# Eight-core two-layer model, KDA attention phase: the first head pair's gate chain is put ahead of its convolutions, and two ScalarE/VectorE steps of the pair loop change places

## The diff under test

Before the loop the transfers of the gate's weights and constants are issued ahead of the convolution and projection weights, TensorE computes f1, beta's input and u before k, q, v and z, ScalarE and VectorE run the gate chain before and between the taps and convolutions, the pair's two constant tables come in another order (the first table is now the one of log and exp; one load fewer in all), and the constant masks are copied before the switch back to it. In the loop, `tap(m, 1)` stands ahead of the silu table's load on ScalarE, and on VectorE `keep_t64(n)` stands ahead of all of q's convolution instead of behind its first two instructions.

```diff
         def pair_weights(n):
             if n == 0:
-                for m in (2, 1, 0, 3):
+                for m in (1, 0, 2, 3):
                     sp.dma_start(w_proj[0][:, m, :, :], W["Wqkvg"][0, :, m]).then_inc(s_wfirst[m].sem, 16)
...
-            sp.dma_start(w_f2[n % 2][:, :], ...)
+                sp.dma_start(w_f2[n % 2][:, :], ...)
         sp.dma_start(xT[:, :, :], ...)
-        sp.dma_start(conv_w[:, :, :, :], W["conv"]).then_inc(s_cin.sem, 16)
-        pair_weights(0)
         sp.dma_start(w_f1[:, :, :], ...); sp.dma_start(w_beta[:, :, :], ...)
         for dst, src in ((alog, ...), (bg, ...), (dt_bias, ...), (onw, ...)): ...
+        sp.dma_start(w_f2[0][:, :], W["Wf2"][:, 0:PW]).then_inc(s_wfirst[4].sem, 16)
+        sp.dma_start(conv_w[:, :, :, :], W["conv"]).then_inc(s_cin.sem, 16)
+        pair_weights(0)
         sp.dma_start(T["table"][:, :], W["table"]).then_inc(s_table.sem, 16)
# TensorE
         pe.wait_ge(*s_in.at(0, 16))
-        for m in (2, 1, 0):
-            for e in range(HEADS):
-                project(0, m, e)
         pe.wait_ge(*s_gin.at(0, 32))
...
-        for m in (4, 3):
+        for m in (4, 1, 0, 2, 3):
             for e in range(HEADS):
                 project(0, m, e)
         pe.wait_ge(*s_table.at(0, 32))
-        keep_warm(pe, K, bank[7], 6)
+        keep_warm(pe, K, bank[7], 7)
# ScalarE
-        act.preload_act_table_set("exp_and_others")
-        act.wait_ge(*s_cin.at(0, 16))
-        for m in (2, 1, 0):
-            tap(0, m)
+        act.preload_act_table_set("natural_log_exp_and_others")
         act.wait_ge(*s_f1.at(0, 1))
         act.copy(f1T[:, :], BG[0][:, 0:TB]).then_inc(s_f1c.sem, 1)
+        act.wait_ge(*s_hin.at(0, 16 * 4))
+        act.activation(alog[:, :], alog[:, :], ACT.Exp).then_inc(s_alog.sem, 1)
+        act.wait_ge(*s_cin.at(0, 16))
+        act.wait_ge(*s_head.at(0, 3))
+        exp_u(0); softplus(0); tap(0, 1); tap(0, 0); decay(0); tap(0, 2)
+        act.preload_act_table_set("silu_and_others")
         act.wait_ge(*s_f1.at(0, 2))
         act.activation(beta[:, :, :], ..., ACT.Tanh, scale=0.5).then_inc(s_bt.sem, 1)
-        act.wait_ge(*s_hin.at(0, 16 * 4))
-        act.activation(alog[:, :], alog[:, :], ACT.Exp).then_inc(s_alog.sem, 1)
-        act.wait_ge(*s_head.at(0, 3))
+        silu(0, 1); silu_z(0); silu(0, 0); silu(0, 2); q_square(0)
+        block_masks()
         act.preload_act_table_set("natural_log_exp_and_others")
-        exp_u(0); softplus(0); decay(0)
-        act.preload_act_table_set("silu_and_others")
-        silu_z(0); silu(0, 2); silu(0, 1); silu(0, 0); q_square(0)
-        act.preload_act_table_set("natural_log_exp_and_others")
-        act.wait_ge(*s_table.at(0, 32))
-        block_masks(); k_norms(0)
+        k_norms(0)
...
-            turned_k(n); exp_u(m); softplus(m); tap(m, 2); decay(m)
+            turned_k(n); exp_u(m); softplus(m); tap(m, 2); decay(m); tap(m, 1)
             act.preload_act_table_set("silu_and_others")
-            tap(m, 1); keep_x64(n); tap(m, 0); silu(m, 2); place_u64(n); silu(m, 1)
+            keep_x64(n); tap(m, 0); silu(m, 2); place_u64(n); silu(m, 1)
# VectorE
-        for m in (2, 1, 0):
-            convs(0, m, range(1, KC))
         ... (head_c from dt_bias and alog)
+        dve.wait_ge(*s_head.at(0, 3))
+        clamp_u(0); excess_u(0)
+        for m in (1, 0, 2):
+            convs(0, m, range(1, KC))
         dve.wait_ge(*s_bt.at(0, 1))
         ... (beta)
-        dve.wait_ge(*s_head.at(0, 3))
         dve.wait_ge(*s_beta.at(0, 1))
-        clamp_u(0); excess_u(0)
...
-            convs(m, 2, (1, 2, 3)); keep_t32(n); turn(n, U32, s_t32, s_u32); convs(m, 1, (1, 2, 3)); convs(m, 0, (1,)); keep_t64(n)
-            convs(m, 0, (2, 3))
+            convs(m, 2, (1, 2, 3)); keep_t32(n); turn(n, U32, s_t32, s_u32); convs(m, 1, (1, 2, 3)); keep_t64(n)
+            convs(m, 0, (1, 2, 3))
             levels(m, n)
```

More of the change, by code:

```diff
@@ L193, in pair_weights @@
                 sp.dma_start(w_proj[n % 2][:, :, :, :], W["Wqkvg"][n]).then_inc(s_wproj[n % 2].sem, 16)
-            sp.dma_start(w_f2[n % 2][:, :], W["Wf2"][:, n * PW:(n + 1) * PW]).then_inc((s_wproj[n % 2] if n else s_wfirst[4]).sem, 16)
+                sp.dma_start(w_f2[n % 2][:, :], W["Wf2"][:, n * PW:(n + 1) * PW]).then_inc(s_wproj[n % 2].sem, 16)
         sp.dma_start(xT[:, :, :], W["xT"].rearrange("(k p) t -> p k t", p=P)).then_inc(s_in.sem, 16)
-        sp.dma_start(conv_w[:, :, :, :], W["conv"]).then_inc(s_cin.sem, 16)
-        pair_weights(0)
         sp.dma_start(w_f1[:, :, :], W["Wf1"].rearrange("(k p) e -> p k e", p=P)).then_inc(s_gin.sem, 16)
```

## The program it belongs to

```python
q = l2norm(silu(conv4(x @ Wq))); k = l2norm(silu(conv4(x @ Wk))); v = silu(conv4(x @ Wv))
beta = sigmoid(x @ Wb)
g = -exp(A_log) * softplus(x @ Wf1 @ Wf2 + dt_bias);  gexp = exp(g)      # the gate chain
def step(S, (q_t, k_t, v_t, ge_t, b_t)):                                # over 256 tokens
    S = S * ge_t[..., None]
    upd = (v_t - einsum('bhk,bhkv->bhv', k_t, S)) * b_t[..., None]
    S = S + einsum('bhk,bhv->bhkv', k_t, upd)
    return S, einsum('bhk,bhkv->bhv', q_t, S) * Dk ** -0.5
o = rmsnorm(o) * o_norm_w * silu(x @ Wg + bg);  out = o @ Wo
# then: norm, MoE of 8 experts, norm, GQA, norm, MHA, MoE of 4 experts, norm
```

## Where the time went without the edit

| what | us |
|---|---|
| median of 3 runs (579.66, 581.92, 601.97) | 581.92 |
| the profiled execution's own time | 580.49 |
| its span on the slowest core, core 2 | 578.7 |
| spans of the eight cores | 566.8 to 578.7 |
| busy in the span: PE / PEld / DVE / ACT / POOL | 500.3 / 377.6 / 332.0 / 229.8 / 135.8 |
| busy in 0 to 30 us: PE / DVE / ACT / POOL | 19.89 / 10.82 / 12.49 / 4.67 |
| busy in 210 to 240 us (one pair of the loop): PE / DVE / ACT / POOL | 27.63 / 26.30 / 17.87 / 13.12 |

### Profiler output for the unedited kernel

The page is one execution under the profiler, slowest core; times in us unless marked ns, Lnnn a source line. Parts: engine busy times, 40 slices in busy tenths (PEclk is TensorE's granted clock), DMA queues, the critical chain, the costliest instruction groups (busy, mean ns, idle before and its releaser), DMA issues. The chain is left out here.

```text
span 578.7 us, 15080 instructions; the slowest of 8 cores (566.8 to 578.7 us)
## 1 busy us (share of the span) xinstructions
PE 500.3 (86%) x6082; PEld 377.6 (65%) x6082; DVE 332.0 (57%) x907; ACT 229.8 (40%) x570; POOL 135.8 (23%) x240
## 2 busy tenths in 40 slices
PE   6659897998989899987979999989969688888895
PEld 4547675766667666664648888864337577777563
DVE  1577888688888888984033222223125677766232
ACT  1636565473847464742222111113532223322421
POOL 1243544235262625351000000001003222222000
PEclk9958899899999999998989999999979899999998
DMA  6720202011020200043006533006950000000000
GB/s 156 227 98 4 84 3 100 6 29 75 3 104 2 102 3 22 3 127 114 1 2 218 200 127 109 1 0 224 316 186 2 0 2 0 2 1 1 0 2 18
DMA packets 24077, 38.70 MB, mean 67 GB/s; under 512 B 4420, under 2 KB 17480, under 8 KB 22344
## 3 DMA queue, kind: packets, MB, share of 16 engines
q1 hardware_dynamic: 24008, 37.73, 20.1%
HBM read 37.46 MB, written 0.26 MB: 65 GB/s over the span
## 5 line engine op out<-in xcount | busy, mean ns | idle before, releaser
L252 POOL TENSOR_TENSOR KQ<-KQ,tot 128x128 f32<-128x128 f32 (+1 forms) x112 | 60.1, 553 | 96.6 <-PE psum L361 72.1
L324 PE MATMUL psum<-xT,w_proj 128*128 128x256 f32 x256 | 67.5, 405 | 4.0 <-DMA w_proj<-in_Wqkvg 4.0
L1174 PE MATMUL psum<-xT,moe_w_in 128*128 128x256 f32 x288 | 64.3, 380 | 0.0
L813 DVE TENSOR_TENSOR KQP<-KQP,tot 128x256 f32<-128x256 f32 x96 | 52.3, 583 | 17.1 <-issue 14.1
L1174 PEld LDWEIGHTS psum<-xT,moe_w_in 128*128 128x128 f32 x288 | 54.4, 190 | 7.9 <-issue 0.7
L59 PE MATMUL psum<-table 128*128 128x384 f32 x122 | 49.3, 534 | 8.3 <-PEq L52 5.7
L324 PEld LDWEIGHTS psum<-xT,w_proj 128*128 128x128 f32 x256 | 47.4, 196 | 11.6 <-issue 4.7
L361 PE MATMUL psum<-KQP,KQ 128*32 128x32 f32 (+2 forms) x1472 | 38.7, 215 | 11.2 <-DVE KQP L813 4.3
L361 PEld LDWEIGHTS psum<-KQP,KQ 128*32 128x32 f32 (+1 forms) x1472 | 29.3, 119 | 29.2 <-DVE near L846 11.5
L1236 DVE TENSOR_TENSOR moe_hid<-moe_th,psum 128x256 f32<-128x256 f32 x32 | 13.4, 421 | 57.9 <-ACT moe_th L1212 57.9
L1576 POOL TENSOR_TENSOR mha_qk<-mha_turned,mha_crossed 128x256 f32<-128x256 f32 x32 | 23.2, 725 | 72.9 <-DVE mha_crossed L1633 72.9
(11 more groups left out here) (281 smaller groups left out, 986.9 us busy)
## 6 DMA issues: line engine op xcount, KB each, us to landing
w_proj<-in_Wqkvg SPq DMA_DIRECT2D x7, 1024.0 KB, 5.8
moe_w_in<-in_moe_gate SPq DMA_DIRECT2D x8, 512.0 KB, 4.5
moe_w_in<-in_moe_up SPq DMA_DIRECT2D x8, 512.0 KB, 6.0
moe_w_down<-in_moe_down SPq DMA_DIRECT2D x8, 512.0 KB, 6.2
w_out<-in_Wo SPq DMA_DIRECT2D x8, 256.0 KB, 3.7
mha_wq<-in_wq SPq DMA_DIRECT2D x1, 2048.0 KB, 9.5
mha_wk<-in_wk SPq DMA_DIRECT2D x1, 2048.0 KB, 15.8
mha_wv<-in_wv SPq DMA_DIRECT2D x1, 2048.0 KB, 22.2
```

Source lines behind the costliest of these rows:

```text
L252: pool.tensor_tensor(k, k, by, ALU.mult).then_inc(s_kr.sem, 1)
L324: ins = pe.matmul(head(bk, e), w_proj[n % 2][:, m, k, e * P:(e + 1) * P], xT[:, k, :], start=(k == 0), stop=(k == 1))
L813: dve.tensor_tensor(kq, kq, by, ALU.mult).then_inc(s_kq.sem, 1)
L1174: ins = pe.matmul(bank[i % IN][:, m * TB:(m + 1) * TB], w_in[s][:, m, k, f * P:(f + 1) * P], xT[:, k, :], start=(k == 0), stop=(k == 1))
```

## Measured

The kernel now needs 0.74% less time.

| | before | after |
|---|---|---|
| ratio, fast runs | 1 | 0.9926 (95%: 0.9898 to 0.9954) |
| median of 14 runs each | 590.75 us | 578.71 us |
| profiled execution, time / slowest core's span | 580.49 / 578.7 | 577.9 / 576.1 |
| spans of the eight cores, mean | 573.1 | 569.0 |
| first pair's diagonal product, mean of 8 cores | 31.7 us | 26.7 us |

In some runs here, and in most runs of the later experiments, a group of cores ran at a low granted clock, under the kernel before too; the ratio above leaves such slow runs out, and the experiments compare cores at a granted clock of 0.95 or more.

A forecast was written before the change was run, and what follows sets the result against it. Before the loop the first gram waits for silu of q behind the gate chain; in the loop VectorE carries the chain. Terms 5.5 + 2.5 = 8 us from about 581 gave 573.0 us, range 568.5 to 578.5.

The forecast's parts named there:

- The prologue: Ahead of the loop: gate's inputs first start the gram 5 us earlier, masks' copies free the diagonal product some 6; about 5.5 us.
- The loop: Pair loop, VectorE's chain: moving k's tap removes nearly all of a 3.0 us wait; with the earlier 64-block copy, 2.5 us.
- the removed wait for k's tap: Loop, before k's convolution: VectorE waits for a tap behind a 1.28 us table load, 3.0 us over seven pairs; nearly all goes.
- TensorE's wait for the 64-block's copy: Loop: the earlier copy takes away a 0.83 us TensorE wait, counted as room rather than time of its own.
- The time to the end moves by about 5.5 us, because the levels behind are the same work.: From the first pair to the end: the gain ahead of the loop, about 5.5 us, was to carry through unchanged levels.
- The rival that was named: Small gate transfers delay projections to near 24, lower granted clock eats the loop's gain: 582 us; no separate chance given.

## Afterwards

### Why the prediction was wrong

**The main cause.** The change gains 7.9 us where it acts, and TensorE loses part of that again, because it runs out of instructions behind weight transfers: in the pair loop it stops in the middle of groups of like matmuls, waiting for its own instructions. Up to the start of the eighth pair it is starved so for 8.6 us a core, against 5.1 before, and these 3.5 us are what the change's lead of 4.4 us there lacks. (A second trace of the same program up to there gave 7.3 us and a lead of 5.8.) Over the first 275 us it is 12.3 against 7.6. With the weight transfers moved out of the stage of the eight levels in both kernels, starvation is 2.1 and 1.9 us, and the change is worth 8.7 us at the start of the eighth pair, and not 4.4.

**The prologue: 5.0 us of 5.5, by terms that were each too large.** The forecast was that the gate chain, put first, lets the first gram start at 24 us, five earlier, and that the mask copies, put ahead of a table load, free the diagonal product some six earlier. The gram started at 24.6 us in the mean of eight cores, but that is 3.1 earlier and not five. The mask copies ended 5.0 us earlier, and the diagonal product, which still starts 0.1 us behind the last of them on every core, came at 26.7 us in place of 31.7. The projections ended at 16.9 to 21.6 us, 19.5 in the mean, near the 19 that were forecast; before it was 18.8.

**The loop: right in size, the part of each edit not shown.** The forecast was 2.5 us from the removed wait for k's tap (3.0 us in seven). The wait is gone and a pair takes 29.5 us in place of 29.9, 2.9 us in seven; with the loop edits alone it took 29.35 to 29.41 on the full-clock cores but one. The edits were made together, and TensorE's wait for the 64-block's copy, up to 1.1 us a pair before, went as well, so that the tap alone brought it is not shown.

**The step that failed: "The time to the end moves by about 5.5 us, because the levels behind are the same work."** The work is the same, but not what it meets. TensorE's instructions come by DMA in packets of 16.4 KB, 256 of them to a packet, and each pair's 1.44 MB of weights is issued 2.8 to 3.3 us behind the start of its gram, by a semaphore of TensorE's own program. The packet that falls due there comes late: at the third pair of the kernel after it lands within 1 us of the weights' end. TensorE stops in mid group: 1.2 us on average at the third pair before, 2.8 after; 2.0 at the eighth before, 3.6 after. Behind the third pair's stop the granted clock falls to the 1.2 GHz level on eight cores after and on three before; on the slowest core it was 0.56 for 5 us. The term was missing from the sum, and the trace of before had it: an idle time of 1.95 us put down to "issue" in the middle of a group of 32 matmuls without a wait.

The Trainium skill, "Runtime: NRT & Kernel Launch", section Instruction fetch mechanics, says that the instruction memory is refilled in blocks of 16 KiB, 256 instructions, over a DMA queue of the sequencer, and that crossing a block is mostly hidden. The traces agree on the block, 0.80 MB in 49 packets; that it is hidden they do not bear out for this kernel, where 12.3 us are not, and the measurement decides.

**Who lengthened the stops.** Not one part. (TensorE runs six warming matmuls ahead of the first gram before, seven after.) Against 7.6 us of starvation for the kernel before, the loop edits alone give 9.8, a seventh warming matmul alone 9.3, the change without its seventh matmul 9.5, and the whole change 12.3. One program traced twice differed by 1.3 us in this up to the eighth pair, so only the larger steps count. The clearest is the stop near 250 us: 3.1 to 4.8 us over the cores with the whole change, and at most 3.0 on any core of the kernels with only a part of it, or none. The traces show that these edits move the place where a packet falls due against the issue of the weights by 0.02 to 0.6 us (from the issue to the start of the instruction 248 ahead of the stop). Why a shift that small makes a packet arrive over 1 us later stays open: it was not shown what the packet queues behind. The place alone does not set the length either: at the third pair of the kernel after it is the same to 0.01 us on all eight cores, and the stop takes 1.7 to 3.9 us. That all cores load at the same moment (they reach the third pair within 1.4 us of each other and not 3.9) was the rival; it was not tested by itself and may have a share.

**The rival that was named**, late projections and a lower granted clock eating the loop's gain, is not what happened in the change itself: the projections ended 0.7 us later in the mean, and the eight cores' mean clock is 0.968 after and 0.966 before. A low clock showed when the stops were removed. With the transfers moved, the cores that kept their clock finished in 552.6 to 561.4 us, but 44 of 48 did not keep it; six of eight in the profile ran the expert stage at 0.81, and the median was 599.4 us beside 601.9 for the kernel before. So the stops' removal is not shown to make the whole kernel faster.

**The range** of 568.5 to 578.5 us missed the median of 578.7 by 0.2; the true fault is the forecast of 8 us where 4.3 came. Part of these 4.3 is luck: the lead had shrunk to 3.0 us at the first expert matmul, and what brought it to 4.1 at the end, in work that the change does not touch, is not known.

### What to carry to other kernels

Idle time of TensorE marked "issue" in the middle of a run of equal matmuls was a missing block of instructions here; count the instructions between two such places and look at what the data queues move then. Keep it apart from an ordinary wait for a semaphore that happens to lie near. In a program of thousands of small matmuls, issue large prefetches while few instructions a microsecond are used (here the projections), not in the stage of small ones (here the levels): that took starvation from 12.3 to 2.1 us, though the whole time did not follow, as most cores then ran at a low granted clock. When a reorder's gain is there locally and gone at the end, compare the start of the same step in each pass, core by core: the pass that lost it stands out. Trace one program twice before reading a difference of 1 us at such a point.

### What the runs showed of the hardware

- A warming matmul left out at 20 us changes the stop near 250 us: 3.6 us became 2.2 in the mean of eight cores, and starvation over 275 us went from 12.3 to 9.5 (two traces of one program differ by 1.3). That is 0.5% of the time, so a difference of this size between two orders of such a program may be that, and not the reorder.
- An instruction packet can come late while weights move: from the instruction 248 ahead of a stop to the packet's start it took 4.0 to 6.4 us with 1.44 MB under way, and 0.9 to 2.5 us with those weights loaded at another time.
- A granted clock of 0.81, held for 118 to 167 us in the expert stage, beside 1.2 and 2.4 GHz (0.5 and 1.0). In the kernel after with its loads moved it came on core 1 at 288 us, after a granted clock of 1.00 since 39 us; at that level 30 us of fully busy TensorE hold 116 matmuls, at full clock 140. On the same chip the cores at 0.95 or more were 40 of 56 (before), 30 of 48 (loop edits alone), 30 of 48 (one warming matmul less), but 4 of 48 and 2 of 32 for the two kernels with few stops. That the stops hold it off is suggested by this and not shown.
